# First attention of a two-layer AdaLN kernel: softmax rows scaled after the values product, VectorE, ScalarE and TensorE reordered

## The diff under test

The probabilities are no longer scaled. GpSimd instead spreads the reciprocals of a pair over 128 columns (`RB`), TensorE transposes that as a sixth unit (`R`, four blocks), VectorE copies it to `RS`, and VectorE multiplies the finished values product with it where ScalarE copied it (`weigh`). VectorE takes units 0, 2, 4 and R, ScalarE 1 and 3. The ring of score banks has three banks where it had four, the output projection has a bank of its own and accumulates pair by pair (`project`), the values product is split into two halves in two steps, and the calls in each step stand in a new order. The rows of gates for the later stage (`gbB`) and one mask are built in a block of their own after the attention instead of ahead of it.

```diff
+            RS = sb(mem, "RS", [P, 2, S])
+            RB = sb(mem, "RB", [P, 2, NT, P])
...
-            ON_ACT = (1, 3, 4)
-            NU, NA, ND = len(UNITS), len(ON_ACT), len(UNITS) - len(ON_ACT)
-            (s_chain, s_var, s_rstd, s_norm, s_xt, s_h, s_hh, s_hl, s_qp, s_qh, s_ql, s_s, s_mx, s_e, s_rc, s_pn, s_pp, s_t, s_ta, s_td, s_o,
+            R = len(UNITS)
+            ON_ACT = (1, 3)
+            NU, NA, ND = R + 1, len(ON_ACT), R + 1 - len(ON_ACT)
+            EVEN_D, ODD_D, EVEN_A, ODD_A = ((R, 0), (2, "q", 4), ("q", 1), (3,))
...
-            SRING, TBANK, O, MISC = 4, 4, bank[6], bank[7]
-            Y_STEP, X_STEP, XT_STEP = 5, 7, H0 - 3
+            SRING, TBANK, TRING, YB, O, MISC = 3, 3, 2, bank[5], bank[6], bank[7]
+            Y_STEP, ROWS_STEP, X_STEP, XT_STEP = 5, 6, 7, H0 - 5
             AFTER = X_STEP + 1
...
-                return bank[TBANK + (p * NU + u) % 2]
+                return bank[TBANK + u % TRING]
...
-                        dve.wait_ge(s_rc, b * H0 + h + 1)
-                        for i in (0, 1, 2):
-                            pn = PN[:, h % 4, PCOL[i]:PCOL[i] + (i + 1) * P]
-                            last = nc.vector.tensor_scalar(pn, pn, rec[:, h % 4, i:i + 1], None, ALU.mult)
-                        last.then_inc(s_pn, 1)
+                    def weigh(b, p, first):
+                        dve.wait_ge(s_o, b * NP0 + p + 1)
+                        unit_taken(dve, b, p, R)
+                        if p >= 0 and not first:
+                            dve.wait_ge(s_y, (b - 1) * NP0 + p + 1)
+                        nc.vector.tensor_tensor(OT[:, p % NP0, :], O, RS[:, p % 2, :], ALU.mult).then_inc(s_oc, 1)
...
+                        if not odd and due(p - 3, first):
+                            weigh(b, p - 3, first)
+                        e = ending(b, h, Y_STEP, first)
+                        if e is not None:
+                            nc.vector.tensor_copy(gcol[:, :], modT[:, 4, bass.ds(e, 1)]).then_inc(s_gate, 1)
                         if h < H0:
                             maxima(b, h, first)
-                        if odd and p + 1 < NP0:
-                            queries_low(b, p + 1)
-                        if nxt is not None and h == XT_STEP + 2:
-                            queries_low(nxt, 0)
+                        e = ending(b, h, X_STEP, first)
+                        if e is not None:
+                            dve.wait_ge(s_ax, e + 1)
+                            xb = X[:, bass.ds(e * NT, NT), :]
+                            nc.vector.tensor_tensor(xb, YB.rearrange("p (i d) -> p i d", i=NT), xb, ALU.add).then_inc(s_x, 1)
                         if h <= H0 and not (first and h == 0):
                             divide(b, h - 1)
-                        if due(p - 1, first):
-                            take(b, p - 1, 2 * odd, first)
+                        for u in EVEN_D if not odd else ODD_D:
+                            if u == "q":
+                                if p + 1 < NP0:
+                                    queries_low(b, p + 1)
+                                elif nxt is not None:
+                                    queries_low(nxt, 0)
+                            elif due(p - (2 if u == R else 1), first):
+                                take(b, p - (2 if u == R else 1), u, first)
...
-                            pn = PN[:, h % 4, PCOL[3]:PCOL[3] + S]
-                            pool.tensor_tensor(pn, pn, rec[:, h % 4, 3:4].broadcast_to([P, S]), ALU.mult).then_inc(s_pp, 1)
+                            if not (first and h < 4):
+                                pool.wait_ge(s_t, (b * NP0 + h // 2 - 1) * NU)
+                            hh = h % 2
+                            wide = rec[:, h % 4, :].unsqueeze(2).broadcast_to([P, NT, HD0])
+                            pool.tensor_tensor(RB[:, (h // 2) % 2, :, hh * HD0:(hh + 1) * HD0], wide, one[:, :].unsqueeze(2).broadcast_to([P, NT, HD0]),
+                                               ALU.mult).then_inc(s_rb, 1)
...
-                        if not odd:
-                            if due(p - 2, first):
-                                take(b, p - 2, 4, first)
-                            if due(p - 3, first):
-                                act.wait_ge(s_o, b * NP0 + p - 2)
-                                if p == 3 and not first:
-                                    act.wait_ge(s_y, b)
-                                act.activation(OT[:, (p - 3) % NP0, :], O, ACT.Copy).then_inc(s_oc, 1)
                         if h < H0:
                             exps(b, h, first)
-                        if due(p - 1, first):
-                            take(b, p - 1, 2 * odd + 1, first)
-                        if not odd and p + 1 < NP0:
-                            queries_high(b, p + 1, first)
+                        for u in EVEN_A if not odd else ODD_A:
+                            if u == "q":
+                                if p + 1 < NP0:
+                                    queries_high(b, p + 1, first)
+                                elif nxt is not None:
+                                    queries_high(nxt, 0, False)
+                            elif due(p - (2 if u == R else 1), first):
+                                take(b, p - (2 if u == R else 1), u, first)
...
-                            pe.wait_ge(s_pn, b * H0 + 2 * p + (1 if u < 2 else 2))
-                            pe.wait_ge(s_pp, b * H0 + 2 * p + (1 if u < 2 else 2))
-                            n = p * NU + u - 2
+                            if u == R:
+                                pe.wait_ge(s_rb, b * H0 + 2 * p + 2)
+                            else:
+                                pe.wait_ge(s_e, (b * H0 + 2 * p + (1 if u < 2 else 2)) * 3)
+                            n = p * NU + u - TRING
                             if not (first and n < 0):
                                 unit_taken(pe, b, n // NU, n % NU)
+                            if u == R:
+                                for i in range(NT):
+                                    last = nc.tensor.transpose(unit_bank(p, u)[:, i * P:(i + 1) * P], RB[:, p % 2, i, :], ident[:, :])
+                                last.then_inc(s_t, 1)
+                                continue
...
+                    def project(b, p, first):
+                        pe.wait_ge(s_oc, b * NP0 + p + 1)
+                        if p == 0 and not first:
+                            pe.wait_ge(s_x, b)
+                        ins = nc.tensor.matmul(YB, WO[:, p % NP0, :], OT[:, p % NP0, :], start=(p % NP0 == 0), stop=(p % NP0 == NP0 - 1))
+                        ins.then_inc(s_y, 1)
...
-                        if not odd and due(p - 2, first):
-                            transposes(b, p - 2, (4,), first)
-                        if due(p - 1, first):
-                            transposes(b, p - 1, (2, 3) if odd else (0, 1), first)
-                        if odd and due(p - 2, first):
-                            values(b, p - 2, first)
-                        if not odd:
-                            if p + 1 < NP0:
-                                pe.wait_ge(s_ql, (b * NP0 + p + 1) * 2)
-                                if h == Y_STEP + 1 and not first:
-                                    pe.wait_ge(s_at, b)
-                                if h == X_STEP + 1 and not first:
-                                    pe.wait_ge(s_x, b)
-                                queries(b, p + 1)
-                        if nxt is not None and h == XT_STEP:
-                            pe.wait_ge(s_ql, (b + 1) * NP0 * 2)
-                            hidden(nxt)
-                        if nxt is not None and h == XT_STEP + 1:
-                            pe.wait_ge(s_hl, nxt + 1)
-                            queries(nxt, 0)
-                        e = ending(b, h, Y_STEP, first)
-                        if e is not None:
-                            if h < H0:
-                                pe.wait_ge(s_ql, (b * NP0 + Y_STEP // 2 + 2) * 2)
-                            pe.wait_ge(s_oc, (e + 1) * NP0)
-                            for q in range(NP0):
-                                last = nc.tensor.matmul(MISC, WO[:, q, :], OT[:, q, :], start=(q == 0), stop=(q == NP0 - 1))
-                            last.then_inc(s_y, 1)
-                        e = ending(b, h, X_STEP, first)
-                        if e is not None:
-                            if h < H0:
-                                pe.wait_ge(s_ql, (b * NP0 + X_STEP // 2 + 2) * 2)
-                            pe.wait_ge(s_at, e + 1)
-                            for i in range(NT):
-                                last = nc.tensor.transpose(MISC[:, i * P:(i + 1) * P], AT[:, i * P:(i + 1) * P], ident[:, :])
-                            last.then_inc(s_ax, 1)
+                        if odd:
+                            if due(p - 1, first):
+                                transposes(b, p - 1, (2, 3), first)
```

(147 more changed lines are left out.)

28 lines of the change are left out of this document (9 added, 19 removed).

## The computation

```python
h = _layernorm(x, axis=-1) * (1 + ca) + sa
# _L0_attn_ref(h, K, V, WQ, WK, WV, WO):
q = jnp.einsum('bsd,hde->bhse', Q, WQ)
...
scores = jnp.einsum('bhse,bhte->bhst', q, k) * scale
scores = jnp.where(causal, scores, -jnp.inf)
wei = jax.nn.softmax(scores, axis=-1)
out = jnp.einsum('bhst,bhte->bhse', wei, v)
out = out.transpose(0, 2, 1, 3).reshape(b, s_q, -1)
return out @ WO
...
x = x + ga * attention
```

## The kernel as it stood

| | |
|---|---|
| median of three runs | 3871.94 us |
| profiled execution, its own time | 3871.77 us |
| its span | 3868.9 us |
| busy over the span | PE 83%, DVE 72%, ACT 55%, POOL 39% |
| stretch 600 to 1000 us, inside the first attention, 72 heads begun | PE busy 371.94 us, DVE 364.40, ACT 271.34, POOL 79.82, granted clock 1.00 |
| the same stretch, waits of DVE's maxima for TensorE | 27.4 us in 5 times, longest 5.5 |
| the same stretch, ACT waiting for transposes | 90.4 us in 36 times |
| queries of one pair, three matmuls (timeline) | start 702.99 us, next matmul starts 703.77 |
| mean of one POOL scaling of 128x512, and of one of 128x256 in a later stage | 1042 ns, 768 ns |

### Profiler output for the unedited kernel

How to read it: one execution, slowest core, us unless ns; L and a number is a source line. 1 busy time by engine, 2 the same in 40 slices (tenths; PEclk the granted TensorE clock), 3 DMA queues, 4 the chain that set the end, 5 groups by cost and what they waited for, 6 DMA issues and landing times. The chain is left out here.

```text
span 3868.9 us, 78554 instructions
## 1 busy us (share of the span) xinstructions
PE 3222.6 (83%) x24350; PEld 2478.9 (64%) x24352; DVE 2781.0 (72%) x6618; ACT 2136.6 (55%) x5189; POOL 1525.2 (39%) x1776
## 2 busy tenths in 40 slices
PE   6999999999999996499995288888888888548998
PEld 3666666666666664379994167667676777547877
DVE  5999999999989995763334578778777877551444
ACT  3666666666666663125553166666666666322443
POOL 1221212221212211137773266666666666414430
PEclk9999999999999997599997599999999999756999
DMA  3000000000000000201113100000000000021111
GB/s 81 1 1 0 0 0 0 0 0 0 0 0 0 0 1 17 84 20 48 47 46 85 38 2 2 2 2 2 2 2 2 2 2 2 14 80 28 36 40 30
DMA packets 75267, 69.41 MB, mean 18 GB/s; under 512 B 17680, under 2 KB 66960, under 8 KB 74400
## 3 DMA queue, kind: packets, MB, share of 16 engines
q1 hardware_dynamic: 53744, 35.79, 3.1%
q0 software_dynamic: 12832, 26.31, 2.5%
q10 hardware_dynamic: 8448, 4.20, 0.4%
HBM read 44.76 MB, written 21.50 MB: 17 GB/s over the span
## 5 line engine op out<-in xcount | busy, mean ns | idle before, releaser
L483 POOL TENSOR_TENSOR PN<-PN,rec 128x512 f32<-128x512 f32 x256 | 266.7, 1042 | 1130.8 <-DVE rec L425 1130.8
L1500 DVE TENSOR_SCALAR PT<-duo 128x384 int32<-128x384 int32 (+1 forms) x768 | 413.6, 593 | 227.6 <-PE duo L1689 220.8
L510 ACT ACTIVATE PN<-duo,nmax 128x512 f32<-128x512 f32 (+3 forms) x1024 | 527.2, 534 | 15.9 <-DVE nmax L418 13.4
L418 DVE TENSOR_REDUCE nmax<-duo 128x1 f32<-128x512 f32 (+3 forms) x1024 | 429.9, 478 | 86.1 <-PE duo L573 85.0
L429 DVE TENSOR_SCALAR PN<-PN,rec 128x128 f32<-128x128 f32 (+2 forms) x768 | 450.2, 639 | 9.0
L1577 ACT ACTIVATE PT<-PT 128x384 f32<-128x384 f32 (+1 forms) x768 | 374.3, 558 | 144.4 <-DVE PT L1500 144.4
L587 PE MATMUL duo<-ident,PN 128*128 128x128 f32 x2560 | 354.8, 277 | 96.7 <-DVE PT L435 61.5
L571 PE MATMUL duo<-KH,QS 128*128 128x256 f32 (+2 forms) x1024 | 412.8, 403 | 4.1 <-DVE QS L408 4.0
L518 ACT ACTIVATE PT<-duo 128x512 f32<-128x512 f32 x384 | 234.8, 612 | 323.2 <-PE duo L587 323.2
L587 PEld LDWEIGHTS duo<-ident,PN 128*128 128x128 f32 x2560 | 273.8, 141 | 141.7 <-ACT PT L518 55.4
L572 PE MATMUL duo<-KL,QS 128*128 128x256 f32 (+2 forms) x1024 | 330.3, 323 | 0.0
(11 more groups left out here) (370 smaller groups left out, 8069.3 us busy)
## 6 DMA issues: line engine op xcount, KB each, us to landing
rows<-hn_h SPq DMA_DIRECT2D x32, 256.0 KB, 2.3
W<-in_w SPq DMA_DIRECT2D x3, 1792.0 KB, 12.7
X<-in_x SPq DMA_DIRECT2D x16, 256.0 KB, 5.4
yg<-ffn SPq DMA_DIRECT2D x16, 256.0 KB, 3.6
yg<-ffn ACTq DMA_DIRECT2D x16, 256.0 KB, 4.1
Y<-in_w SPq DMA_DIRECT2D x2, 2048.0 KB, 9.8
out<-X SPq DMA_DIRECT2D x16, 256.0 KB, 2.3
hg<-rows,idx POOLq DMA_INDIRECT x136, 2.6
```

The lines of the kernel that those rows point to most:

```text
L418: ins = nc.vector.reduce_max(nmax[:, h % 2, i:i + 1], bank[(3 * h + k) % SRING][:, c:c + (i + 1) * P], AX, negate=True)
L483: pool.tensor_tensor(pn, pn, rec[:, h % 4, 3:4].broadcast_to([P, S]), ALU.mult).then_inc(s_pp, 1)
L510: ins = act.activation(PN[:, h % 4, pc:pc + (i + 1) * P], bank[(3 * h + k) % SRING][:, c:c + (i + 1) * P], ACT.Exp, bias=nmax[:, h % 2, i: ...
L1500: nc.vector.tensor_scalar(PT[:, h % PRING, c:c + w].bitcast(I32), bank[(3 * h + k) % SRING][:, m:m + w].bitcast(I32), 0x7FFFFFFF, None, AL ...
```

## Forecast, written ahead of the run

VectorE bounds the first attention before, TensorE after: 80 us a batch plus 3 of waits is 83, 6 less; over 16 batches 96 us, less about 6 for the new block, gives 3782 us, range 3730 to 3855.

## Measured

Run time went down by 1.5%.

The kernel after the change takes 3810.92 us (median of four runs, 3808.84 to 3817.89), against 3870.89 us for the kernel before on the same chip: a ratio of 0.9847, 95% interval 0.9835 to 0.9859, or 60 us less. The forecast was 3782 us, 89 to 90 us less, in a range of 3730 to 3855.

What follows compares the result with a forecast made beforehand.

Steps and rivals of the forecast that it cites:

- 1.79 us of scaling: First attention, kernel before: VectorE's scaling of the probabilities, 1.79 us of its 5.08 us a head, which the change takes off.
- VectorE set the pace before, and needs 73 us a batch after: First attention: VectorE's operations stand end to end, near the measured 89 us a batch; without scaling it needs 73 us.
- TensorE becomes the limit: First attention after the change: VectorE falls to 73 us a batch, below TensorE's 80 us, so TensorE sets the pace.
- A pair costs TensorE 9.9 us, a batch 80: TensorE: scores, transposes, values, queries, projection and four more transposes make 9.9 us a pair; with hidden rows and gates, 80.
- the projection, put at about 0.45 us: TensorE's output projection: its share of a pair's time, about 0.45 us in the sum of 9.9 us.
- 3.3 us: Kernel before: TensorE's output projection runs once a batch in one 3.3 us block, part of VectorE's 5.5 us wait.
- the 1.73 that was used twice: TensorE's scores in the first attention: the forecast counted 3.46 us of scores for a pair.
- 3 us of waits a batch: First attention: allowance for having only two transpose and three score banks, raising a batch from 80 to 83 us.
- The new block gives back about 6 us: The new block at the end no longer hides under the input's load, giving back about 6 us of the gain.
- Lockstep of the engines as the way to slower: VectorE waits about 1 us each step for the first score tile; batch 91 us or more, about 3920 us; slower: 0.08.

## Review

### Why the prediction was right on the side and too large in size

The main cause of the 60 us is that VectorE had been the limit in the first attention, and that the change takes the scaling of the probabilities off it, half of which had been waiting. Before, a head cost VectorE 1.79 us of scaling, of which the smallest tile took 1.17 us although it has the fewest elements. With GpSimd's scaling left out alone, that tile took 0.29 us, a batch fell from 88.36 to 82.42 us and the kernel from 3871.62 to 3775.28 us. With all scaling left out a batch took 82.43 us. So beyond that wait nothing more was to be had from VectorE in the old order. The change pays for this with the transposes that normalise the output (unit R): without unit R, its copy and its spreading the kernel after takes 3757.68 us instead of 3810.92, a batch 81.33 instead of 84.80.

- *VectorE set the pace before, and needs 73 us a batch after.* Right as to the limit. VectorE is busy 329.69 of 400 us after, which is 70 us in a batch of 84.8, and an added copy for each pair, 88 us of work, moved the time by 2 to 4 us. The 1.79 us of scaling was taken for work; 0.88 of it was a wait for GpSimd. As all of it went, the sum did not suffer.
- *TensorE becomes the limit.* Right. It is busy for all of the 400 us read, and two query products fewer in each pair took 58 us off, where their spacing of 0.23 us makes 59.
- *A pair costs TensorE 9.9 us, a batch 80.* This step failed: a pair costs 10.47 and a batch 84.80. The largest mis-sized term was the projection, put at about 0.45 us. The row of its block that was read had seven records in 3.27 us, which is 0.47 each, but it was cut at the end of the window, and an fp32 product makes two records. The whole block is not 3.3 us, as the prediction says, but this (timeline of TensorE before, with the next scores):

```profile
708.77 7.13 PE L639 MATMUL duo<-OT,WO 128*128 128x512 f32 x16
715.35 0.79 PE L571 MATMUL duo<-KH,QS 128*128 128x512 f32 x1
```

That is 16 records for eight products, 0.89 us for each. In the new stream a projection adds 0.76 us (10.47 less the other groups of a pair). With seven of eight projections cut to 16 columns, each gave 0.58 back and 0.14 were left, or 0.72. So this term explains about 0.3 of the missing 0.6 us.
- *The other 0.3 us for a pair* lies in the seams between groups, the places where one kind of work follows another. Scores that follow transposes took 1.82 us, where the 1.73 that was used twice is of scores behind queries: 0.18 for two heads. The old batch ran the values products in one group of 16 (2.30 us); the new one runs two groups of eight, 1.23 us each: 0.16. The four transposes of unit R took 0.52, not 0.48, and the other twenty 2.31, not 2.4.
- *3 us of waits a batch.* None came on TensorE in the stretch read. That is luck: the allowance hid more than half of the error above, as 83 was forecast where 84.8 was measured. Without it the forecast would have been 3734 us.
- *The new block gives back about 6 us.* It costs 7.7 us at its place, and the attention begins 2.9 us earlier, so about 5.
- *Lockstep of the engines as the way to slower.* It did not happen: the longest wait of VectorE's maxima was 0.7 us after, where 5.5 us came once a batch before. In the stretch read, TensorE never stands idle with three score banks and two transpose banks.

What the new order itself is worth: with no scaling and no unit R, the kernel took 3757.68 us in the new order and 3769.83 in the old one, and a batch is 1.10 us shorter in the new. The forecast gave the order no price of its own. What it is worth beside the old scaling, or beside unit R, no run shows.

The balance for a batch is thus 5.93 us less from relieving VectorE, 1.10 less from the order, and 3.47 more for unit R: 3.56 less, or 57 us in 16 batches.

### What to carry to other kernels

When an operation on VectorE runs beside one on GpSimd, compare its mean by shape. A small tile that takes longer than a large one is likely to be waiting, and taking away the other engine's operation can be worth as much as removing one's own. When a change hands the limit to TensorE, price every product over a whole block, from its first start to a start well behind it, and check how many records one product makes; one start behind a projection showed 0.47 us of its 0.76. Once the new limit has no gaps, relief elsewhere bought nothing here. The next step would be fewer products on TensorE: unit R costs 3.47 us a batch, and no run has tried a way to scale without it.

### What the runs showed of the hardware

GpSimd can hold VectorE until its own instruction is nearly done. In the kernel before, a 128x128 `tensor_scalar` from SBUF to SBUF on VectorE took 1167 ns beside a GpSimd operation of 1042 ns, and 287 ns with that operation gone; the two larger ones behind it took 341 and 408 ns in either case, within 7 ns. The two start together, and VectorE's ends 0.09 us after GpSimd's (timeline of the kernel before):

```profile
708.46 1.17 DVE L429 TENSOR_SCALAR PN<-PN,rec 128x128 f32<-128x128 f32 x1
708.50 1.04 POOL L483 TENSOR_TENSOR PN<-PN,rec 128x512 f32<-128x512 f32 x1 [4.59 <-DVE rec L425]
```

Copies that read PSUM are not held. In the kernel after, GpSimd's 0.61 us operation runs beside such a copy for 0.50 us, and the copy takes its usual time (timeline):

```profile
1402.28 0.66 DVE L435 COPY PT<-duo 128x512 f32<-128x512 f32 x1
...
1402.44 0.61 POOL L494 TENSOR_TENSOR RB<-rec,one 128x256 f32<-128x256 f32 x1 [4.56 <-DVE rec L422]
```

The Trainium skill, "SBUF — State Buffer", section "Who interferes with whom", states that `tensor_scalar` and copies can take a port pair shared with GpSimd as an exclusive lock in their two-port modes, and that VectorE operations with at most one SBUF input outside those modes do not contend. The trace agrees: 1167 against 287 ns for the first kind, 0.66 us beside a GpSimd operation for the second.

An fp32 product of 512 columns took 0.89 us in a row of eight (7.13 us for 16 records), while fp32r products of the same width started 0.23 us apart. The Trainium skill, "FP8 and Floating Point Precision", section "TensorE Precision Notes", says that true FP32 makes four passes through the array. As an estimate from that page, four times the 0.23 is 0.92 us, and the trace agrees within 0.03.

What stands next to a group changes its cost. From the start of three fp32r query products to the start of the next group took 0.87 us where fp32 values products followed, and 0.78 us where fp32 transposes or scores followed. Scores took 1.73 us behind queries and 1.82 behind transposes.
